# Eight weighted rows summed by TensorE, and the last layer's rows added into two arrays

### What is the reference?

```python
x = x + _L1_ffn_ref(_L1_cond_ref(x, ...), ...)
x = x + _L2_ffn_ref(_L2_cond_ref(x, ...), ...)
x = x + _L3_ffn_ref(_L3_cond_ref(x, ...), ...)

# end of _L1_ffn_ref: eight rows of each token, weighted and summed
unsorted = unsorted.reshape(-1, TOP_K, H).astype(jnp.float32)          # TOP_K = 8
out = jnp.einsum('tke,tk->te', unsorted, routing_weights.astype(jnp.float32))

# _L2_ffn_ref: rows rounded to float8 by their own scale, 512 -> 2 x 1408 -> 512
qx, sx, sc = _reorder_quantize_x(xf, up_reorder_index)
g = _qlinear(qx, sx, sc, w_gate, up_reorder_index, out_idx=down_reorder_index)
u = _qlinear(qx, sx, sc, w_up, up_reorder_index, out_idx=down_reorder_index)
t = jax.nn.silu(g) * u
qt, st, sct = _reorder_quantize_x(t, down_reorder_index)
y = _qlinear(qt, st, sct, w_down, down_reorder_index)

# end of _L3_ffn_ref: 64 experts of 64 places each, their rows added to their tokens
yr = y[e_s, pos_c] * jnp.where(valid, w_s, 0.0)[:, None]
return jnp.zeros((T, D), x.dtype).at[tok_s].add(yr)
```

### Which lines change?

The per-row weights are split into three bf16 parts once. For each tile ScalarE makes 24 scaled unit matrices (8 rows, 3 parts), and TensorE multiplies them with the gathered rows into one PSUM tile; ScalarE copies the sum out. The products of the middle are redistributed: GpSimd scales the Silu by the row scale, VectorE multiplies with the up product straight from PSUM. The order of the queues is rewritten, with the weighted sum between the third and fourth block of gate and up. In tiles3 the even and odd tiles add to two scratch arrays, each with its own semaphore, and a new last stage adds the two arrays into `out_rows`.

```diff
-            sp.dma_start(out_rows[TOKENS:, :], blank[:, 0:DIM]).then_inc(filled, 16)
+            sp.dma_start(sums[0][TOKENS:, :], blank[:, 0:DIM]).then_inc(filled, 16)
+            sp.dma_start(sums[1].rearrange("(a p) n -> p a n", p=r_out.tile),
+                         blank[:, 0:DIM].unsqueeze(1).broadcast_to([r_out.tile, TOKENS // r_out.tile + 1, DIM])).then_inc(filled, 16)
...
             def gather(i):
-                after(pool, combined, K * (i - 2))
+                after(pool, combined, i - 2)
                 for k in range(K):
                     pool.indirect_dma_start(got[i % 3][:, k, :], None, y_rows, bass.IndirectOffsetOnAxis(ap=slot_of[:, i, k:k + 1], axis=0))\
                         .then_inc(got_in[i % 3], 16)
             def middle(i):
-                after(pool, t_round, LINKS * i)
                 for b in range(NB):
-                    n = NB * i + b
-                    pool.wait_ge(u_scaled, n + 1)
-                    pool.tensor_tensor(u[:, b, :], u[:, b, :], row_scale[:, F8_INNER + b * NC:F8_INNER + (b + 1) * NC], ALU.mult)\
-                        .then_inc(u_whole, 1)
-                    pool.wait_ge(u_whole, n + 1)
-                    pool.wait_ge(sil_done, n + 1)
-                    pool.tensor_tensor(t[:, b * NC:(b + 1) * NC], sil[:, b, :], u[:, b, :], ALU.mult).then_inc(t_done, 1)
+                    pool.wait_ge(sil_done, NB * i + b + 1)
+                    pool.tensor_tensor(sil[:, b, :], sil[:, b, :], row_scale[:, F8_INNER + b * NC:F8_INNER + (b + 1) * NC], ALU.mult)\
+                        .then_inc(sil_scaled, 1)
...
+            def combine(i):
+                pe.wait_ge(got_in[i % 3], 16 * K * (i // 3 + 1))
+                pe.wait_ge(idents_done, PARTS * K * (i + 1))
+                after(pe, row_kept, i - 1)
+                after(pe, h_kept, i)
+                for k in range(K):
+                    for part_of in range(PARTS):
+                        last = pe.matmul(ps_tok[:, :], scaled_ident[i % 2][:, part_of, k, :], got[i % 3][:, k, :],
+                                         start=k == 0 and part_of == 0, stop=k == K - 1 and part_of == PARTS - 1)
+                last.then_inc(combined, 1)
...
-            def gate_up(i):
+            def gate_up(i, b):
                 pe.wait_ge(qh_kept, i + 1)
-                for b in range(NB):
-                    after(pe, g_scaled, NB * i + b - 1)
-                    after(pe, u_scaled, NB * i + b - 1)
-                    for half, ps in enumerate((ps_g, ps_u)):
-                        for kt in range(CT):
-                            last = pe.matmul(ps[b % 2][:, 0:NC], qhT[i % 2][:, kt, :],
-                                             qwT[:, kt, half * F8_INNER + b * NC:half * F8_INNER + (b + 1) * NC],
-                                             start=kt == 0, stop=kt == CT - 1)
-                    last.then_inc(gu_done, 1)
+                after(pe, t_done, NB * i + b - 1)
+                if b == 2:
+                    after(pe, route_step, PLACED * (i - 1) + KEPT)
+                for half, ps in enumerate((ps_g, ps_u)):
+                    for kt in range(CT):
+                        last = pe.matmul(ps[b % 2][:, 0:NC], qhT[i % 2][:, kt, :],
+                                         qwT[:, kt, half * F8_INNER + b * NC:half * F8_INNER + (b + 1) * NC],
+                                         start=kt == 0, stop=kt == CT - 1)
+                last.then_inc(gu_done, 1)
...
             pe.wait_ge(gw_in, 16)
             for step in range(TT + 2):
                 if real(step - 1):
-                    gate_up(step - 1)
+                    gate_up(step - 1, 0)
+                    gate_up(step - 1, 1)
                 if real(step - 2):
                     logits(step - 2)
                     turn_rows(step - 2)
+                if real(step - 1):
+                    gate_up(step - 1, 2)
+                if real(step):
+                    combine(step)
+                if real(step - 1):
+                    gate_up(step - 1, 3)
                 if real(step):
                     turn_total(step)
                 if real(step - 2):
...
-            def gate(i):
-                for b in range(NB):
-                    act.wait_ge(gu_done, NB * i + b + 1)
-                    after(act, t_done, NB * i)
-                    act.activation(u[:, b, :], ps_u[b % 2][:, :], ACT.Copy, scale=hscale[i % 2][:, :]).then_inc(u_scaled, 1)
-                    act.wait_ge(g_scaled, NB * i + b + 1)
-                    act.activation(sil[:, b, :], g[:, b, :], ACT.Silu).then_inc(sil_done, 1)
+            def scale_idents(i):
+                after(act, combined, i - 1)
+                for k in range(K):
+                    for part_of in range(PARTS):
+                        act.activation(scaled_ident[i % 2][:, part_of, k, :], ident_bf[:, :], ACT.Copy,
+                                       scale=part[:, part_of, i * K + k:i * K + k + 1]).then_inc(idents_done, 1)
+            def keep_total(i):
+                act.wait_ge(combined, i + 1)
+                after(act, total_turned, i - 1)
+                act.activation(total[i % 2][:, :], ps_tok[:, :], ACT.Copy).then_inc(total_kept, 1)
+            def gate(i, b):
+                act.wait_ge(g_scaled, NB * i + b + 1)
+                after(act, t_done, NB * (i - 1) + b + 1)
+                act.activation(sil[:, b, :], g[:, b, :], ACT.Silu).then_inc(sil_done, 1)
...
+            act.wait_ge(parts, 8)
+            scale_idents(0)
             for step in range(TT + 2):
                 if real(step - 1):
-                    gate(step - 1)
+                    gate(step - 1, 0)
+                    gate(step - 1, 1)
                 if real(step - 2):
                     keep_rows(step - 2)
+                if real(step - 1):
+                    gate(step - 1, 2)
+                if real(step):
+                    keep_total(step)
+                if real(step - 1):
+                    gate(step - 1, 3)
+                if real(step - 2):
                     exponents(step - 2)
                 if real(step):
                     sigmoid_in(step)
                 if real(step - 1):
                     spread(step - 1, t_round, t, spread_t, tinv20, t_spread)
+                if real(step + 1):
+                    scale_idents(step + 1)
+                if real(step - 1):
                     keep_qt(step - 1, 0)
...
-            def combine(i):
-                got_i, w = got[i % 3], weight_of[:, i, :]
-                dve.wait_ge(got_in[i % 3], 16 * K * (i // 3 + 1))
-                after(dve, total_turned, i - 1)
-                link = linked(combined, K * i)
-                link(1, dve.tensor_scalar(acc[:, :], got_i[:, 0, :], w[:, 0:1], None, ALU.mult))
-                for k in range(1, K):
-                    dst = total[i % 2] if k == K - 1 else acc
-                    link(k + 1, dve.scalar_tensor_tensor(dst[:, :], got_i[:, k, :], w[:, k:k + 1], acc[:, :], ALU.mult, ALU.add))
+            def split_weights():
+                link = linked(parts, 0)
+                flat = weight_of[:, :, :].rearrange("p t k -> p (t k)")
+                link(1, dve.tensor_copy(part_bf[:, :], flat))
+                link(2, dve.tensor_copy(part[:, 0, :], part_bf[:, :]))
+                link(3, dve.tensor_tensor(rest[:, :], flat, part[:, 0, :], ALU.subtract))
+                link(4, dve.tensor_copy(part_bf[:, :], rest[:, :]))
+                link(5, dve.tensor_copy(part[:, 1, :], part_bf[:, :]))
+                link(6, dve.tensor_tensor(rest[:, :], rest[:, :], part[:, 1, :], ALU.subtract))
+                link(7, dve.tensor_copy(part_bf[:, :], rest[:, :]))
+                dve.tensor_copy(part[:, 2, :], part_bf[:, :]).then_inc(parts, 1)
...
-            def scale_g(i):
-                for b in range(NB):
-                    dve.wait_ge(gu_done, NB * i + b + 1)
-                    after(dve, t_done, NB * i)
-                    dve.scalar_tensor_tensor(g[:, b, :], ps_g[b % 2][:, 0:NC], hscale[i % 2][:, :], row_scale[:, b * NC:(b + 1) * NC],
-                                             ALU.mult, ALU.mult).then_inc(g_scaled, 1)
+            def scale_g(i, b):
+                dve.wait_ge(gu_done, NB * i + b + 1)
+                after(dve, sil_done, NB * (i - 1) + b + 1)
+                dve.scalar_tensor_tensor(g[:, b, :], ps_g[b % 2][:, 0:NC], hscale[i % 2][:, :], row_scale[:, b * NC:(b + 1) * NC],
+                                         ALU.mult, ALU.mult).then_inc(g_scaled, 1)
+            def gated(i, b):
+                dve.wait_ge(sil_scaled, NB * i + b + 1)
+                dve.scalar_tensor_tensor(t[:, b * NC:(b + 1) * NC], ps_u[b % 2][:, :], hscale[i % 2][:, :], sil[:, b, :],
+                                         ALU.mult, ALU.mult).then_inc(t_done, 1)
...
                 if real(step - 1):
-                    scale_g(step - 1)
+                    scale_g(step - 1, 0)
+                    scale_g(step - 1, 1)
```

(94 more changed lines are left out.)

### What does the profiler show before the change?

The page is one execution under the profiler, slowest core; times in us unless marked ns, Lnnn a source line. Parts: engine busy times, 40 slices in busy tenths (PEclk is TensorE's granted clock), DMA queues, the critical chain, the costliest instruction groups (busy, mean ns, idle before and its releaser), DMA issues. The chain is left out here.

```text
span 4026.1 us, 45043 instructions
## 1 busy us (share of the span) xinstructions
PE 2099.5 (52%) x8359; PEld 1104.5 (27%) x8360; DVE 2276.1 (57%) x3312; ACT 1065.4 (26%) x1937; POOL 1718.1 (43%) x1938
## 2 busy tenths in 40 slices
PE   0000012288788789992321157777344445387776
PEld 0000002144444445551111033333222223232222
DVE  6568873177777774114576467887577777311111
ACT  0010000143433432110101056666344444211110
POOL 0005542544444442005327546665667776322222
PEclk9999995599888989996655589999766666688888
DMA  8786766523232333215743255545642221276654
GB/s 213 172 181 136 152 171 266 195 84 115 91 120 94 120 107 133 70 57 143 252 174 119 84 184 180 166 153 164 164 124 76 69 55 29 62 211 180 183 175 125
DMA packets 229969, 558.46 MB, mean 139 GB/s; under 512 B 75261, under 2 KB 100478, under 8 KB 222596
## 3 DMA queue, kind: packets, MB, share of 16 engines
q1 hardware_dynamic: 144868, 317.70, 25.1%
q0 software_dynamic: 60976, 187.20, 15.9%
q10 hardware_dynamic: 24048, 52.70, 5.5%
HBM read 636.95 MB, written 289.52 MB: 230 GB/s over the span
## 5 line engine op out<-in xcount | busy, mean ns | idle before, releaser
L1444 PE MATMUL tiles_ps_g<-tiles_wgu,tiles_xgT 128*128 (+1 forms) x2056 | 722.3, 494 | 5.0 <-DVE tiles_mid L1539 2.2
L1462 PE MATMUL tiles_ps_y<-tiles_wd,tiles_midT 128*128 (+2 forms) x1222 | 509.7, 534 | 5.5
L1444 PEld LDWEIGHTS tiles_ps_g<-tiles_wgu,tiles_xgT 128*128 128x128 f32 (+2 forms) x2056 | 322.7, 164 | 254.9 <-issue 167.2
L1795 POOL TENSOR_TENSOR all_hT<-all_hT 128x512 f32<-128x512 f32 x192 | 245.6, 1300 | 304.9 <-DVE all_hT L1753 301.1
L1486 ACT ACTIVATE tiles_xgT<-tiles_ps_x 128x512 bf16<-128x512 bf16 (+2 forms) x353 | 196.7, 557 | 555.3 <-PE tiles_ps_x L1432 544.7
L1412 POOL DMA_DIRECT2D l_y_rows<-tiles_y x289 | 168.5, 583 | 366.9 <-DVE tiles_y L1550 347.2
L732 POOL DMA_INDIRECT l_x_rows<-send_rows,send_picked x208 | 212.8, 1023 | 140.5 <-DVE send_picked L700 77.4
L1444 PE MATMUL tiles_ps_u<-tiles_wgu,tiles_xgT 128*128 x776 | 266.4, 486 | 0.0
L1536 DVE RECIPROCAL tiles_den<-tiles_den 128x192 bf16<-128x192 bf16 x192 | 259.8, 1353 | 6.6
L1432 PE MATMUL tiles_ps_x<-all_ident,tiles_xg 128*128 128x128 f32 (+1 forms) x644 | 101.1, 287 | 307.6 <-DMA tiles_xg<-l_x_rows 167.1
L1539 DVE TENSOR_TENSOR tiles_mid<-tiles_sil,tiles_ps_g 64x192 f32<-64x192 f32 x64 | 22.2, 346 | 356.3 <-ACT tiles_sil L1498 341.1
(11 more groups left out here) (304 smaller groups left out, 4513.9 us busy)
## 6 DMA issues: line engine op xcount, KB each, us to landing
tiles_wgu<-l_gate_up SPq DMA_DIRECT2D x97, 1536.0 KB
tiles_wd<-l_down SPq DMA_DIRECT2D x97, 768.0 KB
tiles_wgu<-l_gate_up_bf SPq DMA_DIRECT2D x192, 384.0 KB
l_x_rows<-route_zeros SPq DMA_DIRECT2D x24, 2048.0 KB, 29.1
tiles_wgu<-in_l_gate_up SPq DMA_DIRECT2D x64, 768.0 KB
tiles_wd<-l_down_bf SPq DMA_DIRECT2D x192, 192.0 KB
l_gate_up<-unpack_gate_up_out ACTq DMA_DIRECT2D x68, 384.0 KB
tiles_xg<-l_x_rows SPq DMA_DIRECT2D x97, 256.0 KB, 3.1
```

The source lines that it names most:

```text
L1444: last = pe.matmul(ps[b][:, 0:hi - lo], xgT[t.j][:, kt, :], home(wgu, at, kt)[:, lo:hi], start=kt == 0, stop=kt == CT - 1)
L1462: last = pe.matmul(ps_y[t.j % 2][:, :], midT[t.j][:, c, :], home(wd, at, c), start=c == 0, stop=c == IC - 1)
L1795: add = lambda a, b: pool.tensor_tensor(a, a, b, ALU.add).then_inc(self.sums, 1)
```

### How fast was the old version?

| what | value |
|---|---|
| median of 3 runs | 4031.47 us |
| the profiled execution's own time | 4027.86 us |
| its span in the trace | 4026.1 us |
| busy share of the span: PE, VectorE, ScalarE, GpSimd | 52%, 57%, 26%, 43% |
| share of the span in the chain that ended last: adds to out_rows | 9% |
| granted TensorE clock, from 3000 to 3500 us (chain stage) | 0.63 to 0.65 |
| granted TensorE clock, from 3700 us to the end (tiles3) | 0.83 |

### What happened to the run time?

Run time went up by 0.61%.

The changed kernel took 4041.41 us (median of 8 runs, 4036.73 to 4061.95), the kernel before in the same comparison 4020.03 us (8 runs, 4011.05 to 4032.34). The ratio is 1.0061, 95% interval 1.0042 to 1.0079: slower by 17 to 32 us. The profiled run of the changed kernel took 4061.95 us, the highest of its eight and 20 us above their median, so its trace is read by stages and not by its whole length.

The account below looks back on a forecast made before the run. The prediction took serial adds to bound the last stage and GpSimd's loop through the products the chain stage: 4031 + 50 (last stage with closing pass) + 25 (chain) = 4106 us, range 4060 to 4150, slower at 0.86.

Parts of the forecast that it names:

- the closing pass: After the last stage: a pass nothing overlaps, 12.6 MB at 224 GB/s, 56 us, plus 5 us for start and barrier.
- the adds stay one after another: Last stage: the facts copy of tile t still waits for the add of tile t-4, before the next add.
- the overlap at the end: Last stage: only the last three adds overlap, put at -10 us.
- the chain stage: Chain stage: the 8 us freed on VectorE are taken by the new order; +1 to +2 us a tile, +25 us.
- the case of the other side: Chain stage: GpSimd issues shrink to 20.5 us, products run faster; 5 us less a tile, ending at 4001 us; faster 0.08.
- The loop: Chain stage: GpSimd's 23.4 us of issues plus about 13 us through the products to Silu, 36 to 40 us.
- The price of the products: Chain stage: 24 TensorE products at 0.35 to 0.44 us each take 8 to 11 us, some 5 at the faster clock.
- ScalarE's 24 copies: Chain stage: 24 small copies, an estimated 8 us, in a gap of 7 us ahead of the quantized rows' copy.
- The base: Whole kernel: the time before the change, taken as 4031 us, to which the forecast costs were added.
- its 75 us: Whole kernel: the forecast's added cost, +50 us for last stage and closing pass, +25 us for the chain stage.

### Why was the prediction right and wrong?

**What made the kernel slower, in one line: the closing pass costs 34 us, and the two arrays that it serves let adds overlap only in the last three of 64 (7 us).** From the last add to the end of the span it was 10.1 us before and 43.9 us after. With the two arrays and the pass alone, the kernel was slower by 0.47% (0.32 to 0.63%); the whole change cost 0.61% (0.42 to 0.79%), and the new chain stage alone 0.03% (0.13% less to 0.19% more).

**Right: the adds stay one after another.** The prediction said that the copy of a tile's facts still waits for the add of the tile four back, and that the next add is issued only behind that copy. The trace after shows the copy waiting 60 times, 339 us in all, and an add waiting for its own array once. Putting the add ahead of the copy in GpSimd's queue, nothing else, took the changed kernel from 4041 us to 3895 us. The same move in the kernel before, with its one array, took it from 4012 us to 3892 us: there the adds still ran one after another, but landed in 4.65 us in place of 6.42 us in the mean, and in the trace the loads that the copy sets free go out 1.9 to 3.3 us behind the add and no longer around its issue. The 10 us put on the overlap at the end were 7 us.

**Wrong in size: the closing pass.** It was given 56 us for 12.6 MB at 224 GB/s, plus 5 us for start and barrier. It took 34 us in all, 30 us of it for the bytes, at about 420 GB/s. The 224 GB/s had been read from a stretch of the last stage, with small transfers between the loads and the DMA engines busy 81% of their time. It was a rate of that stage, not of the engines; the pass issues eight loads of 1 MB, in rows of 8 KB, in its first 2 us. The pass was put 27 us too high.

**Wrong in sign: the chain stage.** It was put at 1 to 2 us more a tile, 25 us in all, since GpSimd's last scale now waits for 24 products that were given 8 to 11 us, and 5 us only for the case of the other side. The loop was described rightly: without 16 of the 24 products the period of a tile fell from 34.6 to 31.4 us, and GpSimd's 22.7 us of issues are followed by its next scale after 0.15 us. The price of the products was wrong: they took 5.34 us, 0.22 us each, at the faster clock level. In the new order they follow blocks, logits and transposes with idle gaps of no more than 1.3 us, while the eleven products of the kernel before from which the price was read, at 0.35 to 0.44 us each, come soon after an idle stretch of about 9 us.

So the loop is 35 us long, not 36 to 40: the time between two rows of issues, put at about 13 us, was 12.4 us, and the room for a loop of up to 40 us, which the price of the products had made, was not there. The start was wrong too: the 36.4 us for a tile before was one turn, while turns of 35.4 and 36.4 us followed each other there and the mean was 35.5 us. A tile now takes 34.6 us, and nearly all of the 0.9 us gained lies in GpSimd's own row of sixteen issues, 22.7 us in place of 23.5 us: its first three gathers take 3.0 us in place of 3.8 us now that VectorE's weighted sum no longer runs beside them. In the trace the stage gains 9 us where 25 us of loss was forecast, 34 us apart; in the total the new chain stage alone cost 1 us (5 us less to 8 us more), 24 us apart. ScalarE's 24 copies, guessed at 8 us in a gap of 7, took 7.1 us and ended 0.18 us before the transposes that ScalarE's next copy waits for: no cost.

**Where the gain of the chain stage went.** With the new chain stage alone the kernel took 4023.64 us beside 4018.34 us, no gain (ratio 0.9987 to 1.0019), though its stage was 8 us shorter in the trace. With two arrays and each add issued first, so that the adds were off the path, the kernel took 0.9719 of the time of the kernel before with the old chain stage and 0.9692 with the new one, 11 us apart; the intervals of the two overlap. Among the five profiled executions of kernels with the copy ahead of the add, the time from first to last add went from 466.6 to 489.1 us, more than the gain. Whether the new chain stage makes the adds longer, or chance did it, stays open.

**The range.** It began at 4060 us; the time was 4041 us. The base was off as well: the prediction added its 75 us to 4031 us, the median of three runs, while eight runs gave 4020 us. In whole-kernel times the two arrays with their pass cost 19 us where 50 us had been forecast, and the new chain stage 1 us where 25 us had been; with the 11 us of the base that makes 66 us, and from 4106 to 4041 us it is 65 us. The intervals are some 6 us wide to each side, so an agreement as close as this is luck. All three erred to the same side, and none made up for another.

### What carries over to other kernels?

- A second buffer, semaphore or array brings nothing while another wait in the same queue stands for the same event. Write the queue's own order down, step by step, with the newest event that each wait needs: here the copy of the facts asked for the add just issued, and moving it one statement down was worth 120 us with one array. The second array then shortened the adds by 37 us more, and its closing pass cost 33 us.
- What an instruction releases matters as much as what it delays: here a copy that freed a buffer just ahead of a small, urgent transfer sent 1.3 MB of loads against it. Issue the urgent transfer first.
- Take the price of a new operation from rows whose surroundings are like its own: a rate of transfer from a stretch that is not held up by its own waits, a product's time from one that follows busy work.

### What did the runs show of the hardware?

- An indirect add of 128 KB took 6.4 us to land in the mean in the kernel before, where 1.3 MB of loads went out beside most adds (in the turn shown from 0.5 us ahead of its issue to 1.2 us behind it), and 4.65 us with the add issued first (loads 1.9 to 3.3 us behind it in the turn shown). With no load beside it, it took 3.6 to 3.7 us in both.
- The closing pass moved bytes between memory and SBUF at 400 to 456 GB/s in most slices of 1 us, with one core running. The Trainium skill, "DMA: Bandwidth & Descriptors", section "Where 436 GB/s comes from", has the fabric at about 435 GB/s and says that for transfers between HBM and SBUF the HBM side, at about 358 GB/s for a core, binds. This trace, with one core running, is above the second figure and at the first; for this case the measurement decides.
- From 3600 to 3800 us, in the last stage, TensorE was busy 79% of the time (157.57 of 200 us) at a granted clock of 0.87 in the kernel before, and 100% at 1.00 with the add issued first and two arrays: with the waits gone, the granted clock rose too.
- GpSimd's issue of a gather took 1.21 to 1.30 us beside VectorE's weighted sum in the kernel before, and 0.96 to 1.03 us at the same place in the row once that sum had gone to TensorE.
